# A transformer layer's attention: the bias bands multiplied by VectorE out of PSUM, the low halves subtracted on GpSimd, three score banks, and the output products held back to the last two pairs of heads

## The edit

ScalarE writes the exponential of a score tile in two pieces: the far columns go to `probs` in SBUF, the columns near the diagonal stay in the score's bank of PSUM. VectorE multiplies those by `exp_bias` out of PSUM into `probs`; the bands grow to 218 or 346 columns, so that each tile has one far side only and the far constants need half as many rows. GpSimd takes all low halves but two of the last head. The scores have three banks, free again after VectorE's band; the rough scores have one pair of banks, and `out_product` shares the projections' bank, so the contexts of the first six pairs are kept in SBUF and their products are issued in the last two pairs. The orders of all queues are new. The core of the diff:

```diff
-BAND = 2 * FAR + P - 2
-OFFS = 2 * (FAR + P - 2) + 1
+NEAR = 2 * FAR + P - 2
+EDGE = P - FAR + 1
+BAND = NEAR + 2 * EDGE
+OFFS = 2 * (FAR + P - 2 + EDGE) + 1
...
     first = P * kt - FAR + 1
-    q0, q1 = max(0, first), min(S, first + BAND)
-    return q0, q1, q0 - first
+    q0, q1 = (0 if kt < 2 else first), (first + NEAR if kt < 2 else S)
+    return q0, q1, q0 - first + EDGE
+
+
+def outer_of(kt):
+
+    q0, q1, _ = band_of(kt)
+    return (q1, S) if kt < 2 else (0, q0)
...
-        def st_bank(kt):
-            return bank[kt % 2]
-
-        PV, PROJ, TURN, WOUT = bank[4], bank[5], bank[6], bank[7]
-
-        FIRST_BANKS = (bank[2], bank[3], TURN, bank[1])
-
-
-        IDLE_ROUGH = ((1, 1), (1, 3), (2, 1), (2, 3), (3, 1))
-
-        def s_twin(n, t):
-            return twin[3 if (n, t) in IDLE_ROUGH else 1]
-
-        def s_bank(n, t, hh):
-            return s_twin(n, t)[:, hh * S:hh * S + S]
+        def st_bank(n, hh, kt):
+            return bank[(8 * n + 4 * hh + kt) % 3]
+
+        TURN, PV, PROJ = bank[3], bank[6], bank[7]
+
+        FIRST_BANKS = bank[2:6]
+
+        ROUGH = twin[2]
 
         def pv_bank(n, hh):
 
-            return PROJ if n >= PAIRS - 2 and hh == 0 else PV
-
-
-        CTX_BANKS = (TURN, PROJ)
-        RESID_BANKS = (bank[3], bank[2])
+            return bank[1] if (n, hh) == (LAST, 1) else PV
...
-            def numerators(n, hh):
-
-                if hh == 0:
-                    pool.wait_ge(bias_in[n], 16)
-                g2 = (2 * n + hh + 1) * BAND
-                for kt in pool_bands(n, hh):
-                    q0, q1, c0 = band_of(kt)
-                    o = (hh * TPB + kt) * S
-                    pool.wait_ge(exp_done, 8 * n + 4 * hh + kt + 1)
-                    pool.tensor_tensor(probs[:, o + q0:o + q1], probs[:, o + q0:o + q1],
-                                       exp_bias[:, g2 - c0:g2 - c0 - (q1 - q0):-1], ALU.mult).then_inc(band_done, 1)
-                for kt in pool_lo_tiles(n, hh):
-                    o = (hh * TPB + kt) * S
-                    pool.wait_ge(band_done, 8 * n + 4 * hh + kt + 1)
-                    pool.tensor_tensor(probs_lo[:, o:o + S], probs[:, o:o + S],
-                                       probs[:, o:o + S].bitcast(BF16)[:, 1:2 * S:2],
-                                       ALU.subtract).then_inc(lo_pool, 1)
+            def lo(n, hh, kt):
+
+                o = (hh * TPB + kt) * S
+                pool.wait_ge(band_done, 8 * n + 4 * hh + kt + 1)
+                pool.tensor_tensor(probs_lo[:, o:o + S], probs[:, o:o + S],
+                                   probs[:, o:o + S].bitcast(BF16)[:, 1:2 * S:2],
+                                   ALU.subtract).then_inc(lo_pool, 1)
...
-            def exponentials(n, hh, kts):
-                for kt in kts:
-
-                    if kt == 0 and n > 0:
-                        act.wait_ge(pv_done, 2 * n - 1 + hh)
-                        act.wait_ge(lo_dve, lo_count(dve_lo_tiles, n - 1, hh))
-                        act.wait_ge(lo_pool, lo_count(pool_lo_tiles, n - 1, hh))
-                    o = (hh * TPB + kt) * S
-                    act.wait_ge(scores_done, 8 * n + 4 * hh + kt + 1)
-                    act.activation(probs[:, o:o + S], st_bank(kt)[:, :], ACT.Exp).then_inc(exp_done, 1)
+            def exponential(n, hh, kt):
+
+                act.wait_ge(scores_done, 8 * n + 4 * hh + kt + 1)
+                if kt == 0 and n > 0:
+                    act.wait_ge(pv_done, 2 * n - 1 + hh)
+                o, (q0, q1) = (hh * TPB + kt) * S, outer_of(kt)
+                act.activation(probs[:, o + q0:o + q1], st_bank(n, hh, kt)[:, q0:q1], ACT.Exp)
+                q0, q1, _ = band_of(kt)
+                act.activation(st_bank(n, hh, kt)[:, q0:q1], st_bank(n, hh, kt)[:, q0:q1], ACT.Exp).then_inc(exp_done, 1)
...
             def band(n, hh, kt):
 
                 q0, q1, c0 = band_of(kt)
                 o, g2 = (hh * TPB + kt) * S, (2 * n + hh + 1) * BAND
+                if hh == 0 and kt == 0:
+                    dve.wait_ge(bias_in[n], 16)
                 dve.wait_ge(exp_done, 8 * n + 4 * hh + kt + 1)
-                dve.tensor_tensor(probs[:, o + q0:o + q1], probs[:, o + q0:o + q1],
-                                  exp_bias[:, g2 - c0:g2 - c0 - (q1 - q0):-1], ALU.mult).then_inc(band_dve, 1)
+                dve.tensor_tensor(probs[:, o + q0:o + q1], st_bank(n, hh, kt)[:, q0:q1],
+                                  exp_bias[:, g2 - c0:g2 - c0 - (q1 - q0):-1], ALU.mult).then_inc(band_done, 1)
...
             def scores(n, hh, kt):
 
                 idx = 8 * n + 4 * hh + kt
-                if idx >= 2:
-                    pe.wait_ge(exp_done, idx - 1)
+                if idx >= 3:
+                    pe.wait_ge(band_done, idx - 2)
...
+            for it in range(1, LAST - 1):
+                tops(it + 1, 1)
                 reciprocals(it - 1, 0)
+                pair_lo_part(it + 2, 0)
+                band(it, 0, 0)
                 normalise(it - 1, 0)
+                tops(it + 1, 2)
+                pair_lo_part(it + 2, 1)
+                band(it, 0, 1)
+                tops(it + 1, 3)
+                band(it, 0, 2)
+                reciprocals(it - 1, 1)
+                band(it, 0, 3)
+                normalise(it - 1, 1)
+                band(it, 1, 0)
+                v_lo_part(it + 2)
+                band(it, 1, 1)
+                tops(it + 2, 0)
+                band(it, 1, 2)
+                band(it, 1, 3)
...
+            scores(LAST - 1, 0, 0)
+            scores(LAST - 1, 0, 1)
+            scores(LAST - 1, 0, 2)
+            rough_scores(LAST, 2)
+            out_product(0)
+            scores(LAST - 1, 0, 3)
+            out_product(1)
+            rough_scores(LAST, 3)
+            scores(LAST - 1, 1, 0)
+            attend(LAST - 2, 1)
+            turn_tops(LAST)
+            scores(LAST - 1, 1, 1)
+            out_product(2)
+            scores(LAST - 1, 1, 2)
+            scores(LAST - 1, 1, 3)
+            out_product(3)
+            turn_context(LAST - 2)
+            attend(LAST - 1, 0)
+            scores(LAST, 0, 0)
+            scores(LAST, 0, 1)
+            scores(LAST, 0, 2)
+            out_product(4)
+            scores(LAST, 0, 3)
+            attend(LAST - 1, 1)
+            scores(LAST, 1, 0)
+            scores(LAST, 1, 1)
+            keep_x(0)
             turn_context(LAST - 1)
+            scores(LAST, 1, 2)
+            spread_the_gate()
+            out_product(5)
+            scores(LAST, 1, 3)
+            attend(LAST, 0)
+            keep_x(1)
```

More of the change, by code:

```diff
@@ L128, in shape_constants @@
     for j in range(TPB):
[L129 to L138, removed]
+        first, end = outer_of(j)
+        for part in range(2):
+            r = 2 * j + part
+            keyrows[1 + r, P * j:P * j + P] = 1
+            for h in range(H):
+                p = h * FAR_ROWS + r
+                select[bucket_of(FAR if j < 2 else -FAR), p] = 1
+                masks[p, part] = 1
+                masks[p, 2 + h] = 1
+                indicator[p] = (q >= first) & (q < end)
     return {"fixed": np.concatenate([np.eye(P, dtype=np.float32), masks], axis=1),
@@ L300, in adaln_program @@
         PROJ_BANK = {(0, 1): PV, (1, 1): PV, (2, 1): PV}
-        MOD_BANK, REL_BANK = bank[2], bank[3]
+        MOD_BANK, REL_BANK, FAR_BANK, BIAS_BANK = bank[2], bank[3], bank[4], bank[5]
         def proj_bank(n, k):
@@ L514, in far_constants @@
             def far_constants():
-                both, lo, rows = far[:, 0:2], far[:, 2:4], far[:, 4:6]
+                both, lo, rows = far[:, 0:1], far[:, 1:2], far[:, 2:3]
                 pool.wait_ge(far_step, 2)
@@ L593, in expert_constants @@
                 pool.tensor_scalar(b2g[:, :], gates[:, 1:2], b2_sum[:, 1:2], None, ALU.mult).then_inc(ffn_ready, 1)
-            for it in range(PAIRS):
+            lo(0, 0, 0)
+            lo(0, 0, 1)
+            lo(0, 0, 2)
+            lo(0, 0, 3)
+            pair_weights_lo(3)
+            lo(0, 1, 0)
+            lo(0, 1, 1)
+            lo(0, 1, 2)
+            lo(0, 1, 3)
+            for it in range(1, LAST - 1):
+                lo(it, 0, 0)
+                if it + 3 < PAIRS:
+                    pair_weights_lo(it + 3)
+                lo(it, 0, 1)
+                lo(it, 0, 2)
+                lo(it, 0, 3)
+                lo(it, 1, 0)
+                lo(it, 1, 1)
+                lo(it, 1, 2)
                 if it == 4:
                     gate_difference()
[L598 to L603, removed]
+                lo(it, 1, 3)
+            lo(LAST - 1, 0, 0)
+            lo(LAST - 1, 0, 1)
+            lo(LAST - 1, 0, 2)
+            lo(LAST - 1, 0, 3)
+            lo(LAST - 1, 1, 0)
+            lo(LAST - 1, 1, 1)
+            lo(LAST - 1, 1, 2)
+            lo(LAST - 1, 1, 3)
+            ffn_weights_lo(0)
+            lo(LAST, 0, 0)
+            lo(LAST, 0, 1)
+            lo(LAST, 0, 2)
+            lo(LAST, 0, 3)
+            lo(LAST, 1, 0)
```

(260 more changed lines are left out.)

124 lines of the change are left out of this document (40 added, 84 removed).

## The program it belongs to

```python
mod = (silu(c) @ wmod).reshape(8, 6, 1, 128)        # sa, ca, ga, sb, cb, gb
ga, gb = (2 * (g >= 0) - 1) * maximum(abs(g), 0.25)  # for each of the two
h = layernorm(x) * (1 + ca) + sa
q, k, v = h @ Wq, h @ Wk, h @ Wv                     # per head
w = softmax(q @ k.T + rel_emb[bucket(key - query)])  # a bias for each head and distance, 32 buckets
x = x + ga * (concat(w @ v) @ Wo)
h = layernorm(x) * (1 + cb) + sb
x = x + gb * (one_of_two_experts(h) + shared_expert(h))   # relu layers, 128 -> 512 -> 128
```

## Baseline

| what | value |
|---|---|
| time, median of 3 | 147.48 us (147.21 to 147.65) |
| span of the profiled execution (slowest core) | 144.9 us |
| TensorE busy, granted clock | 132.4 us (91%), 0.99 |
| VectorE busy | 122.4 us (84%) |
| ScalarE busy | 75.7 us (52%) |
| GpSimd busy | 99.6 us (69%) |
| 57 to 68 us: TensorE, VectorE, ScalarE, GpSimd busy | 10.17, 10.12, 6.72, 10.06 of 11.00 us |
| 101 to 110 us: the same | 7.25, 8.66, 4.83, 7.04 of 9.00 us |
| GpSimd's bands (L561), 62 of them | 0.717 us each |
| GpSimd's split of 128 columns of weights (L511) | 0.395 us |
| VectorE's low part of a projection (L930), of V (L936) | 0.670, 0.678 us |
| VectorE's reciprocal (L958) | 0.170 us |

### Profiler output for the unedited kernel

The page is one execution under the profiler, slowest core; times in us unless marked ns, Lnnn a source line. Parts: engine busy times, 40 slices in busy tenths (PEclk is TensorE's granted clock), DMA queues, the critical chain, the costliest instruction groups (busy, mean ns, idle before and its releaser), DMA issues.

```text
span 144.9 us, 3506 instructions; the slowest of 8 cores (142.7 to 144.9 us)
## 1 busy us (share of the span) xinstructions
PE 132.4 (91%) x1328; PEld 72.4 (50%) x1331; DVE 122.4 (84%) x209; ACT 75.7 (52%) x149; POOL 99.6 (69%) x130
## 2 busy tenths in 40 slices
PE   6989999997979999999999899979599999999982
PEld 2433344372645647537457364556375894344430
DVE  1767979899999999999998999999995968796432
ACT  5136557847455564755945737737426511475530
POOL 1416055999999899999999999967927999000000
PEclk9999999999999999999999999999959999999999
DMA  4996899698028878595611840950000000000002
GB/s 117 192 199 216 172 199 210 140 270 191 19 49 174 199 182 180 117 223 117 155 44 43 175 98 1 204 106 1 0 5 0 0 5 0 0 0 2 5 0 72
DMA packets 11345, 14.78 MB, mean 102 GB/s; under 512 B 1408, under 2 KB 7968, under 8 KB 11328
## 3 DMA queue, kind: packets, MB, share of 16 engines
q1 hardware_dynamic: 11040, 14.33, 43.7%
q10 hardware_dynamic: 288, 0.23, 0.9%
HBM read 7.69 MB, written 0.55 MB: 57 GB/s over the span
## 4 chain that ended last, share of the span: by engine, by line
PE 53%; DVE 36%; issue 5%; ACT 3%; POOL 1%; DVEq 0%; ACTq 0%; POOLq 0%
DVE probs_lo L925 15%; DVE row_max L908 12%; PE twin L1068 5%; PE twin L1197 5%; PE twin L1208 5%; PE twin L1180 4%; PE twin L1291 3%; DVE v_lo L936 3%; PE twin L1241 2%; PE twin L1243 2%; PE twin L1242 2%; PE twin L1456 2%; PE twin L1442 2%; PE twin L1458 2%; PE twin L1445 2%
## 5 line engine op out<-in xcount | busy, mean ns | idle before, releaser
L561 POOL TENSOR_TENSOR probs<-probs,exp_bias 128x218 f32<-128x218 f32 (+1 forms) x62 | 43.1, 717 | 8.4 <-ACT probs L657 8.2
L657 ACT ACTIVATE probs<-twin 128x512 f32<-128x512 f32 x64 | 36.1, 595 | 13.2 <-PE twin L1208 12.7
L925 DVE TENSOR_TENSOR probs_lo<-probs 128x512 f16<-128x512 f32 x39 | 39.4, 1039 | 0.5 <-POOL probs L561 0.5
L908 DVE TENSOR_REDUCE row_max<-twin 128x2 f32<-128x1024 f32 x28 | 34.0, 1217 | 2.1 <-PE twin L1180 2.0
L566 POOL TENSOR_TENSOR probs_lo<-probs 128x512 f16<-128x512 f32 x25 | 33.5, 1359 | 0.1
L1241 PE MATMUL twin<-v_hi,probs 128*128 128x65 f16 x240 | 24.1, 196 | 2.9 <-DVE probs_lo L925 1.8
L1241 PEld LDWEIGHTS twin<-v_hi,probs 128*128 128x128 bf16 x240 | 22.3, 99 | 5.7 <-DVE probs_lo L925 3.1
L1197 PE MATMUL twin<-op_a 128*128 128x512 f16 x64 | 24.9, 389 | 0.0
L1208 PE MATMUL twin<-op_b 81*128 81x512 f16 x64 | 24.8, 388 | 0.0
L1243 PE MATMUL twin<-v_hi,probs_lo 128*128 128x65 f16 x240 | 24.1, 195 | 0.0
L1242 PE MATMUL twin<-v_lo,probs 128*128 128x64 f16 x240 | 24.1, 195 | 0.0
(11 more groups left out here) (161 smaller groups left out, 238.0 us busy)
## 6 DMA issues: line engine op xcount, KB each, us to landing
op_a<-parts SPq DMA_DIRECT2D x32, 128.0 KB, 2.6
exp_bias<-bias_scratch SPq DMA_DIRECT2D x8, 308.0 KB, 4.5
op_b<-parts SPq DMA_DIRECT2D x16, 128.0 KB, 2.9
w_raw<-in_w SPq DMA_DIRECT2D x7, 256.0 KB, 5.4
w_raw<-in_w SPq DMA_DIRECT2D x2, 768.0 KB, 7.0
x<-in_x SPq DMA_DIRECT2D x1, 256.0 KB, 3.3
w_raw<-in_w SPq DMA_DIRECT2D x2, 128.0 KB, 5.4
op_b<-const_keyrows SPq DMA_DIRECT2D x1, 256.0 KB, 7.5
```

What stands on the lines that cost most here:

```text
L561: pool.tensor_tensor(probs[:, o + q0:o + q1], probs[:, o + q0:o + q1], exp_bias[:, g2 - c0:g2 - c0 - (q1 - q0):-1], ALU.mult).then_inc(ban ...
L657: act.activation(probs[:, o:o + S], st_bank(kt)[:, :], ACT.Exp).then_inc(exp_done, 1)
L908: dve.reduce_max(row_max[:, t:t + TPB + 1:TPB], s_twin(n, t)[:, :].rearrange("p (h c) -> p h c", c=S), AXX).then_inc(top_done, 2)
L925: dve.tensor_tensor(probs_lo[:, o:o + S], probs[:, o:o + S], probs[:, o:o + S].bitcast(BF16)[:, 1:2 * S:2], ALU.subtract).then_inc(lo_dve, 1)
```

## A guess before measuring

Three engines were taken to end close together in the middle pairs, with VectorE's work about 12.3 us. About 3.3 us saved there less 1.5 us in the last two pairs gave about 1.8 us of gain: 145.6 us, between 142.4 and 148.4.

## On the chip

Faster: a run takes 2.8% less time than it did.

The changed kernel takes 143.06 us (median of four, 142.8 to 143.79) against 147.34 us for the kernel before in the same runs: a ratio of 0.9724, 95% interval 0.9691 to 0.9758. That is 4.3 us less, where 1.9 us had been forecast; the direction was right, the size was not.

A forecast was written before the change was run, and what follows sets the result against it.

The forecast's parts named there:

- VectorE's work and GpSimd's shrink: Middle pairs: VectorE falls from 12.3 to 11.4 us a pair, GpSimd from 12.0 to 10.7 us.
- the splits of weights: GpSimd's timings of 256 columns at 0.66 us and 128 at 0.40, giving about 1.2 us for 512.
- the five middle pairs save 0.5 to 0.8 us each: Each of the five middle pairs gets shorter by that much, about 3.3 us in all.
- VectorE's sum for a pair: Middle pairs: VectorE's instruction times added up, 12.3 us before the change and 11.4 us after it.
- a distance of 12.3 us: Middle pairs before the change: the same reduction of the rough scores comes back after 12.3 us.
- TensorE loses a product per middle pair: Pairs 2 to 5: TensorE sheds one output product of 1.06 us in each.
- the last two pairs lose 1.5 us: Last two pairs: four products, 4.2 us, land where TensorE had some room, costing 1.5 us.
- the start stays: Start of the kernel: no change in time, as for the feed-forward tail.
- The way to the other side: Middle pairs: banks free later, GpSimd's low halves still 1.31 us, TensorE waits; 149.5 us, chance of slower 0.24.

## Looking back

### Why the forecast had the direction right and the size too small

**The main cause.** The larger part of the gain comes from VectorE and GpSimd no longer holding each other up. Before, VectorE took low halves with both operands in SBUF beside GpSimd; the same 512 columns took VectorE from 0.68 to 1.55 us and GpSimd from 1.03 to 1.55 us. After, VectorE's bands read one operand from PSUM and take 0.38 or 0.51 us whether GpSimd runs or not, and GpSimd's 62 low halves take 1.04 us each, within 6 ns. Writing the exponential to SBUF again, so that the band reads two operands there, and nothing else, took the kernel from 143.06 to 150.81 us, slower than the 147.1 us of the kernel before in those runs. It is not the only source. On cores that neither a late transfer nor the gap of the last section holds up, the five pairs 1 to 5 went from 60.89 to 53.42 us, and with the operand in SBUF again they took 58.33 us: 4.9 us of the 7.5 us hang on its place. The other 2.6 us, 2.1 us of them in pair 1, came with the rest of the change (products held back, a third bank, lighter work for GpSimd, new orders), and no run takes these apart at that point.

**That VectorE's work and GpSimd's shrink, GpSimd's because no low half runs on VectorE beside it: right.** The forecast put a band at 0.45 us; it is 0.44 us in the mean. It put GpSimd's low half at 1.2 us, out of the splits of weights; it is 1.04 us, so GpSimd had more room than forecast (7.7 to 9.1 us busy in a pair of 10.8).

**That the five middle pairs save 0.5 to 0.8 us each: the step that failed.** They saved 6.0 us together (61.83 to 55.83 us), 1.2 us each, against 3.3 us forecast, and that in spite of a gap of 2.25 us in pair 2. One by one, pair 1 saved 2.53 us, pair 3 1.90 (0.9 of them a late transfer that TensorE had waited for before), pair 4 1.01 and pair 5 2.14, and pair 2 lost 1.58. The forecast came to its saving from VectorE's sum for a pair, which was to fall from 12.3 to 11.4 us; that term was mis-sized. The pairs 1, 3 and 4 take 10.81 or 10.82 us, with TensorE busy throughout and VectorE for 10.4 us, and pair 5 10.16 us: 0.6 and 1.2 us below the 11.4 us that VectorE was thought to need. Besides, pair 1 had taken 13.34 us and not the 12.3 us put for every pair, so it had 1.0 us more to give. VectorE's sum was made of the recorded durations, and those overlap. VectorE in one pair of the changed kernel (timeline: start us, us):

```profile
71.14 0.51 DVE L950 TENSOR_TENSOR probs<-twin,exp_bias 128x346 f32<-128x346 f32 x1
71.77 1.23 DVE L940 TENSOR_REDUCE row_max<-twin 128x2 f32<-128x1024 f32 x1
72.92 0.51 DVE L950 TENSOR_TENSOR probs<-twin,exp_bias 128x346 f32<-128x346 f32 x1
73.34 0.17 DVE L989 RECIPROCAL recip<-twin 128x4 f32<-128x4 f32 x1
73.43 0.35 DVE L950 TENSOR_TENSOR probs<-twin,exp_bias 128x218 f32<-128x218 f32 x1
```

The reduction lasts 1.23 us, but the band behind it starts 1.15 us after it; the band lasts 0.51 us, and the reciprocal starts after 0.42 us. Over the pair, 19 such instructions add up to some 11.7 us of durations (four reductions of 1.22, eight bands of 0.44, parts of the projections of 0.69, 0.69 and 0.68, two normalisations of 0.42, two reciprocals of 0.17), and they fit in 10.4 us. The Trainium skill says as much in "Perfetto Trace Analysis", section "Optimizing Scalar/DVE Operations": the write-acknowledgement part of a profiled VectorE instruction overlaps with the next one. The trace agrees that they overlap, by 0.08 to 0.09 us in these lines. The forecast's sum for the kernel before had the same fault, and a slip besides (its own terms make 12.6 us, not 12.3); that it met a distance of 12.3 us was partly chance, since VectorE was busy for 11.1 to 11.9 us in the pairs 2 to 5, and one pair earlier the same reduction comes back after 11.83 us.

**That TensorE loses a product per middle pair: right, but not the main source of the gain.** With the products back in their middle pairs the changed kernel took 143.65 us, the same within the measurement. A pair with one was 0.67 us longer, and on cores without the gap of the last section the five pairs took 56.10 instead of 53.42 us, so the move is worth something that the time of the slowest core does not show. In the kernel before, the four products left out gave a ratio of only 0.992, because VectorE and GpSimd, 11.12 and 11.55 us busy in a pair of 11.55, held the pair up without TensorE.

**That the last two pairs lose 1.5 us: too much.** They are 0.58 us longer (23.25 to 23.83 us). Before, TensorE was idle for 3.35 us there (0.87 and 2.48), mostly waiting for VectorE; it is idle for 0.79 us now. That the start stays was wrong by 0.89 us, and the part behind the pairs by 0.6 us.

**The way to the other side, score banks held too long: it did not come, thanks to the third bank.** With two banks and the rest as changed the kernel took 164.51 us, TensorE waiting for the bands in four of the eight score tiles of a middle pair.

How much of the gain the new order of the queues has of its own was not tried: no single edit undoes it.

### What to carry to other kernels

When VectorE and GpSimd both work on SBUF, look at the spread of one shape's durations, not at the mean: here a range of more than two to one in VectorE's equal instructions was the sign that they held each other up, and reading one operand of VectorE's from PSUM ended it. Hold the PSUM bank longer for that only with a further bank to pay for it. For the least time that an engine's work needs, add the distances from start to start, or take the busy time of a stretch; a sum of recorded durations comes out too long, here by over 1 us in a pair.

### What was not expected of the hardware

In pair 2 of the changed kernel TensorE stands still in the middle of one head's `attend`, between matmuls that wait for nothing the trace shows. The waits of TensorE in 20 to 125 us:

```profile
PE twin L1286 <- issue: 2.2, 1, 2.2
```

Five other cores show it in the same stretch at 1.1 to 2.2 us, and with the products in the middle pairs it was 1.6 us on the slowest core. It makes pair 2 take 13.23 us instead of 10.81. The cores 5 and 7 do not show it, and their pair 2 takes 10.82 us.

The DMA packets of the traces point to instructions that arrive late. Each core fetches them in packets of 16 KB (queue q8, kind instruction). On all six cores the gap ends 1.4 to 1.5 us after such a packet has landed: on core 2 it lands at 53.50 us, and TensorE, still since 52.61 us, goes on at 54.86 us. On the cores 5 and 7 the packet had landed at 50.55 and 44.53 us, before TensorE came to that point. No run tested this, so the cause is not shown.
